# The preparation of the weights as the first job of the expert lane, beside the first attention, in a four-layer transformer kernel

### What does this kernel compute?

```
x = x + tanh(g_xattn[0]) * L0_xattn(layernorm(x), ctx)          # relu of the projections, softmax
x = x + tanh(g_ffn[0])   * L0_ffn(layernorm(x))                 # 8 experts of selu and a gate net, top 2
x = x + tanh(g_xattn[1]) * L1_xattn(layernorm(x), ctx, adj, mask)
x = x + tanh(g_ffn[1])   * L1_ffn(layernorm(x))                 # weights quantised to -1, 0, 1
    # scale = 1 / clip(mean(abs(w)), 1e-5);  wq = clip(round(w * scale), -1, 1) / scale
x = x + tanh(g_xattn[2]) * L2_xattn(layernorm(x), ctx, mask)
x = x + tanh(g_ffn[2])   * L2_ffn(layernorm(x))                 # 8 experts, W + B A (rank 16), top 2
x = x + tanh(g_xattn[3]) * L3_xattn(ctx, ctx, layernorm(x))     # heads tiled 16 times: Wo is summed
x = x + tanh(g_ffn[3])   * L3_ffn(layernorm(x))                 # 16 small experts a head, top 2
```

### What was edited?

The setup stage goes away as a stage of its own. SyncE loads only `ident`, the first context, the first turn's `x` and five small weights ahead of the lanes; the other three turns of `x` are issued behind the 12 DMAs of the first query stack. The preparation becomes a generator `prepare()` that runs as the first job of lane `f` on each engine, interleaved with attention (0, 0) by new `ORDER` strings. ScalarE issues the loads of the other weights, the expert ring behind the setup's own, at most four at a time (`AT_ONCE`), and each piece of the preparation waits for its own weights (`arrived`). It works in three PSUM banks (5 to 7) by pieces of 512 columns. The weights that are read only there lie in buffers that attention (0, 0) does not use. Attention (1, 0) waits on every engine for the end of the preparation and all loads (`ready`). The order strings also differ in later places. A branch of the attention bias that no turn took goes away with its buffer `b1q`, and the context gets a buffer `cr` of its own.

```
-def jobs_of(turns):
-
-    return [(i, a) for a in range(4) for i in range(turns)]
+ATTENTIONS = [(i, a) for a in range(4) for i in range(TURNS)]
+EXPERTS = [(i, n) for n in range(3) for i in range(TURNS)]
...
+def first_then(start, rest):
+
+    yield from start
+    yield from rest
...
-        "a108 f6 a5 f4 a f3 a2 f5 a f9 a6 f7 a4 f4 a19 f2 a2 f2 a5 f3 a4 f4 a4 f4 a7 f3 a6 f2 a4 f6 a8 f3 a6 f4 "
...
+        "a4 f a7 f6 a16 f2 a4 f a2 f a7 f a25 f a5 f a38 f16 a6 f5 a3 f3 a f15 a6 f4 a4 f3 a2 f2 a2 f2 a8 f4 a5 "
...
-        b1q = sb("b1q", [P, 2, NT, S], bf16)
-        cr = b1q[:].rearrange("p n t k -> p (n t k)").bitcast(f32)[:, 0:T].rearrange("p (t d) -> p t d", t=NT)
+        cr = sb("cr", [P, NT, D])
...
+        wo_of = [homes["hT"][:, (6 + e) * F0:(7 + e) * F0] for e in range(2)]
+        wo_of += [tile[:] for tile in (xT[1], xT[2], xT[3], cT[2], cT[3])]
+        wo_of += [acc[:].rearrange("p t d -> p (t d)"), W["l0_wo8"]]
+        wo_sums = [homes["rl"][:, e * P:(e + 1) * P] for e in range(E0)] + [xn[1][:, 0, :]]
...
-        set_up = sem("set_up")
-
-        def end_setup(eng):
-
-            eng.drain().then_inc(set_up, 1)
-            eng.wait_ge(set_up, 5)
+        def loaded(n):
+
+            return sem(f"loaded_{n % AT_ONCE}"), 16 * (n // AT_ONCE + 1)
+
+        def arrived(eng, *names):
+
+            last = {}
+            for name in names:
+                n = SETUP_ORDER.index(name)
+                last[n % AT_ONCE] = max(n, last.get(n % AT_ONCE, 0))
+            for n in last.values():
+                eng.wait_ge(*loaded(n))
+
+        def ready(eng):
+
+            eng.wait_ge(sem("prepared"), 2)
+            for n in range(AT_ONCE):
+                eng.wait_ge(*loaded(N_SETUP + len(LATER_WEIGHTS) - 1 - n))
...
-            pool.wait_ge(sem("setup_loaded"), 16 * len(SETUP_WEIGHTS))
-
-            wo = [W["l0_wo"][:, e, :] for e in range(E0)] + [W["l0_wo8"]]
-            for e in range(E0 + 1):
-                part = [wo[e][:, fc * P:(fc + 1) * P] for fc in range(NC0)]
-                step(pool.tensor_tensor(wo_sum[:, e, :], part[0], part[1], ALU.add))
-                for fc in range(2, NC0):
-                    step(pool.tensor_tensor(wo_sum[:, e, :], wo_sum[:, e, :], part[fc], ALU.add))
-            pool.engine_nop().then_inc(sem("wo_sum"), 1)
-
-            for dst, src in ((l2_bias_q, W["mask0_q"]), (l2_bias_k, W["mask0_k"])):
-                step(pool.tensor_scalar(dst[:], src, 0.0, NEG, ALU.is_equal, ALU.mult))
-            end_setup(pool)
+            pool.memset(vA[:, :, :, DH:DH + 1], 1.0).then_inc(sem("cleared"), 1)
+
+            def prepare():
+
+                for e in range(E0 + 1):
+                    yield
+                    arrived(pool, (*WO_PARTS, "l0_wo8")[e])
+                    part = [wo_of[e][:, fc * P:(fc + 1) * P] for fc in range(NC0)]
+                    step(pool.tensor_tensor(wo_sums[e], part[0], part[1], ALU.add))
+                    for fc in range(2, NC0):
+                        step(pool.tensor_tensor(wo_sums[e], wo_sums[e], part[fc], ALU.add))
+                pool.engine_nop().then_inc(sem("wo_sum"), 1)
+                yield
+                arrived(pool, "mask0_q", "mask0_k")
+                step(pool.tensor_scalar(l2_bias_q[:], W["mask0_q"], 0.0, NEG, ALU.is_equal, ALU.mult))
+                pool.tensor_scalar(l2_bias_k[:], W["mask0_k"], 0.0, NEG, ALU.is_equal, ALU.mult)\
+                    .then_inc(sem("prepared"), 1)
+                yield
+                pool.wait_ge(sem("prepared"), 2)
...
+                if (i, a) == (1, 0):
+                    yield
+                    ready(pool)
...
-            pe.wait_ge(sem("setup_loaded"), 16 * len(SETUP_WEIGHTS))
-
-            for m, (a, b) in enumerate((("l2_a1", "l2_b1"), ("l2_a3", "l2_b3"))):
-                for e in range(E2):
-                    last = pe.matmul(ps[:, 4 * m + e // 2, (e % 2) * H2:(e % 2 + 1) * H2],
-                                     W[a][:, e, :], W[b][:, e, :], start=True, stop=True)
-                last.then_inc(sem("lora"), 1)
-            pe.wait_ge(sem("merged"), 1)
-            for e in range(E2):
-                for hc in range(NH2):
-                    i = NH2 * e + hc
-                    last = pe.matmul(ps[:, i // 4, (i % 4) * P:(i % 4 + 1) * P],
-                                     W["l2_a2"][:, e, hc * P:(hc + 1) * P], W["l2_b2"][:, e, :],
-                                     start=True, stop=True)
-            last.then_inc(sem("lora"), 1)
-
-            pe.wait_ge(sem("merged"), 2)
-            pe.wait_ge(sem("wo_sum"), 1)
-            pe.matmul(bank(4, P), W["ones"], wo_sum[:, 0, :], start=True, stop=True)
-            for e in range(E0):
-                last = pe.matmul(ps[0:E0, 5, 0:P], W["pick"][:, e, :], wo_sum[:, e + 1, :],
-                                 start=e == 0, stop=e == E0 - 1)
-            last.then_inc(sem("colsum"), 1)
-
-            pe.wait_ge(sem("wsum_ready"), 1)
-            pe.matmul(bank(6, 2), W["ones"], wsum[:], start=True, stop=True).then_inc(sem("wabs"), 1)
-            end_setup(pe)
+            pe.wait_ge(sem("first_loaded"), 16 * len(FIRST_WEIGHTS))
+            pe.wait_ge(sem("tg_ready"), 2)
+
+            def prepare():
+
+                for n in range(12):
+                    m, c = divmod(n, 4)
+                    to = bank(5 + n % 3)
+                    if c == 0:
+                        yield
+                        arrived(pe, *(("l2_a1", "l2_b1"), ("l2_a3", "l2_b3"), ("l2_a2", "l2_b2"))[m])
+                    if n >= 3:
+                        yield
+                        pe.wait_ge(sem("merged"), n - 2)
+                    if m < 2:
+                        up, down = (("l2_a1", "l2_b1"), ("l2_a3", "l2_b3"))[m]
+                        for k in range(2):
+                            last = pe.matmul(to[:, k * H2:(k + 1) * H2], W[up][:, 2 * c + k, :],
+                                             W[down][:, 2 * c + k, :], start=True, stop=True)
+                    else:
+                        for k in range(4):
+                            e, hc = divmod(4 * c + k, NH2)
+                            last = pe.matmul(to[:, k * P:(k + 1) * P], W["l2_a2"][:, e, hc * P:(hc + 1) * P],
+                                             W["l2_b2"][:, e, :], start=True, stop=True)
+                    last.then_inc(sem("lora"), 1)
+                yield
+                pe.wait_ge(sem("merged"), 10)
+                pe.wait_ge(sem("wo_sum"), 1)
+                arrived(pe, "ones", "pick")
+                pe.matmul(bank(5, P), W["ones"], wo_sums[0], start=True, stop=True)
+                for e in range(E0):
+                    last = pe.matmul(ps[0:E0, 5, P:2 * P], W["pick"][:, e, :], wo_sums[e + 1],
+                                     start=e == 0, stop=e == E0 - 1)
+                last.then_inc(sem("colsum"), 1)
+                yield
+                pe.wait_ge(sem("merged"), 11)
+                pe.wait_ge(sem("wsum_ready"), 1)
+                pe.matmul(bank(6, 2), W["ones"], wsum[:], start=True, stop=True).then_inc(sem("wabs"), 1)
+                yield
+                pe.wait_ge(sem("prepared"), 2)
...
-            act.wait_ge(sem("setup_loaded"), 16 * len(SETUP_WEIGHTS))
+            act.wait_ge(sem("first_loaded"), 16 * len(FIRST_WEIGHTS))
             act.activation(tg[:], W["g"][:], ACT.Tanh).then_inc(sem("tg_ready"), 1)
-            act.activation(ident_b[:], W["ident"][:], ACT.Copy)
-            end_setup(act)
+            act.activation(ident_b[:], W["ident"][:], ACT.Copy).then_inc(sem("tg_ready"), 1)
+
+            def prepare():
+
+                yield
+                for n in range(N_SETUP):
+                    if n >= AT_ONCE:
+                        yield
+                        act.wait_ge(*loaded(n - AT_ONCE))
+                    name = SETUP_ORDER[n]
+                    if name in WO_PARTS:
+                        e = WO_PARTS.index(name)
+                        to, source = wo_of[e], A["l0_wo"][:, e, :]
+                    else:
+                        to, source = W[name] if name in SETUP_ONLY else W[name][:], A[name]
+                    act.dma_start(to, source).then_inc(sem(f"loaded_{n % AT_ONCE}"), 16)
+                for k in range(RING):
+                    yield
+                    act.wait_ge(*loaded(N_SETUP - RING + k))
+                    expert_in(act, k)
+                for n, name in enumerate(LATER_WEIGHTS, N_SETUP):
+                    if n >= N_SETUP + AT_ONCE:
+                        yield
+                        act.wait_ge(*loaded(n - AT_ONCE))
+                    source = A[name].bitcast(bf16) if WEIGHTS[name][1] == "b" else A[name]
+                    act.dma_start(W[name][:], source).then_inc(sem(f"loaded_{n % AT_ONCE}"), 16)
+                yield
+                act.wait_ge(sem("prepared"), 2)
...
-            dve.wait_ge(sem("setup_loaded"), 16 * len(SETUP_WEIGHTS))
-            for n, name in enumerate(("l1_w1", "l1_w2")):
```

(212 more changed lines are left out.)

22 lines of the change are left out of this document (11 added, 11 removed), and 77 rows, old and new, of the table ORDER.

### Where does the old version spend its time?

One profiled execution on the slowest core, in us unless ns is written; L12 is line 12 of the kernel. 1 busy time (PEld: TensorE's weight loads), 2 busy tenths in 40 slices (PEclk: granted clock), 3 DMA queues, 4 the chain that ended last, 5 costly groups with the idle time before them and its releaser, 6 DMA issues. The chain is left out here.

```text
span 1607.3 us, 20955 instructions
## 1 busy us (share of the span) xinstructions
PE 1195.7 (74%) x7549; PEld 615.7 (38%) x7580; DVE 980.8 (61%) x2724; ACT 757.0 (47%) x1052; POOL 380.2 (24%) x450
## 2 busy tenths in 40 slices
PE   2646796996978879464465738889789898679488
PEld 1413464563545535322131213544444555311212
DVE  2445746666578796786877456464473646663833
ACT  0025373762844546053263425527239333469477
POOL 4504211030212403315021110200100000257275
PEclk9968798997988879656567868999999999779699
DMA  8413122131221312102011010110200000242352
GB/s 262 107 23 71 35 67 59 41 84 36 59 61 53 66 54 60 20 15 53 2 20 20 15 26 2 22 19 2 40 2 1 1 1 1 52 118 94 53 164 73
DMA packets 49222, 78.56 MB, mean 49 GB/s; under 512 B 15056, under 2 KB 34272, under 8 KB 48496
## 3 DMA queue, kind: packets, MB, share of 16 engines
q0 software_dynamic: 18752, 34.69, 9.2%
q1 hardware_dynamic: 25616, 25.25, 7.5%
q10 hardware_dynamic: 4752, 17.30, 3.7%
HBM read 52.63 MB, written 2.10 MB: 34 GB/s over the span
## 5 line engine op out<-in xcount | busy, mean ns | idle before, releaser
L1479 DVE TENSOR_REDUCE nm<-ps 128x4 f32<-128x1024 f32 x128 | 151.2, 1220 | 69.4 <-PE ps L719 69.0
L909 PEld LDWEIGHTS ps<-l_ring,hT 128*128 128x128 f32 x1152 | 151.1, 202 | 57.2 <-issue 52.6
L519 POOL DMA_DIRECT2D kS<-kp x144 | 81.4, 573 | 383.1 <-PE ps L748 381.1
L719 PE MATMUL ps<-kS,qS 48*128 48x256 bf16 x768 | 90.6, 335 | 104.4 <-DVE nm L1476 39.1
L1701 DVE SCALAR_TENSOR_TENSOR hT<-ex,rl 128x512 f32<-128x512 f32 x144 | 100.3, 710 | 104.2 <-ACT rl L1255 69.8
L909 PE MATMUL ps<-l_ring,hT 128*128 128x128 f32 x1152 | 156.9, 288 | 8.3 <-DVE y L1667 3.4
L457 POOL TENSOR_TENSOR rstd<-vare,mhalf 128x4 f32<-128x4 f32 x40 | 43.1, 1077 | 500.9 <-DVE vare L1396 458.8
L928 PE MATMUL ps<-xT,l_ring 128*128 128x512 f32 x288 | 158.2, 651 | 1.9 <-DMA l_ring<-in_l_wio 0.9
L1254 ACT ACTIVATE ex<-ps,l_exp_bias 128x512 f32<-128x512 f32 x144 | 99.3, 689 | 122.4 <-PE ps L928 119.4
L1205 ACT ACTIVATE pT<-ps 128x1024 f32<-128x1024 f32 x128 | 128.1, 1025 | 42.3 <-PE ps L748 41.5
L771 PE MATMUL ps<-pT,vA 128*32 128x256 f32 x1536 | 119.6, 439 | 23.1 <-ACT oT L1181 16.7
(11 more groups left out here) (289 smaller groups left out, 2142.0 us busy)
## 6 DMA issues: line engine op xcount, KB each, us to landing
l_ring<-in_l_wio ACTq DMA_DIRECT2D x33, 512.0 KB, 3.6
kS<-kp POOLq DMA_DIRECT2D x144, 64.0 KB, 3.7
qS<-qp SPq DMA_DIRECT2D x144, 64.0 KB
l_ring<-f_gate_rows POOLq DMA_DIRECT2D x32, 256.0 KB, 3.8
kS<-f_gate_rows POOLq DMA_DIRECT2D x32, 256.0 KB, 3.9
w_l_w<-in_l_w SPq DMA_DIRECT2D x3, 1024.0 KB
pT<-in_l_wo SPq DMA_DIRECT2D x1, 2048.0 KB
m<-in_mask_q POOLq DMA_DIRECT2D x4, 512.0 KB, 4.5
```

Of the source, the lines that this page charges most:

```text
L719: last = pe.matmul(bank(sl + g)[:, qt * S:(qt + 1) * S], qS[row:row + KS, j, at:at + P], kS[row:row + KS, j, b * S:(b + 1) * S], start=not ...
L909: last = pe.matmul(bank(7)[:, t * P:(t + 1) * P], hT[:, e % 2, fc, t * P:(t + 1) * P], wo[:, fc * P:(fc + 1) * P], start=fc == 0, stop=fc ...
L1479: ins = dve.tensor_reduce(nm[:, 2 * b:2 * b + 2, :, j].rearrange("p t g -> p g t"), ps[:, sl:sl + 2, :].rearrange("p g (t k) -> p g t k", ...
```

### How long did it take before?

| part of the profile of before | value |
|---|---|
| profiled execution, its own time | 1609.1 us |
| its span | 1607.3 us |
| PE (TensorE matmul) busy | 1195.7 us, 74% |
| PEld (weight load) busy | 615.7 us, 38% |
| DVE (VectorE) busy | 980.8 us, 61% |
| ACT (ScalarE) busy | 757.0 us, 47% |
| POOL (GpSimd) busy | 380.2 us, 24% |
| DMA, mean of the span | 78.56 MB, 49 GB/s |

### Did it help?

Change in run time: -0.58%.

The changed kernel takes 1606.88 us (median of 15 runs, 1597.11 to 1615.52), the kernel before 1616.37 us in the same comparison (15 runs). The ratio is 0.9942 (95% interval 0.9927 to 0.9956): some 9.4 us faster, where 45 us had been forecast.

A forecast was written before the change was run, and what follows sets the result against it. Where the change acts, the transfers and then the chain of one attention were taken to bind. 1615 less 53 (earlier start) plus 8 (delay of the first attention) gave 1570 us, 8 times in 10 between 1554 and 1590.

The forecast's parts named there:

- the forecast allowed 8: First attention: delay by moved setup work, put at 5 to 12 us and entered in the sum as 8 us.
- The start, 53 us earlier: Kernel start: first matmul, needing only the identity and a context, comes at 6 to 9 us instead of 60.63.
- No gain and no loss between issue of the query stack and first score: First attention: big loads run beside the two stacks as x and ring did; no gain counted in the 15 us.
- The preparation delays the attention by 5 to 12 us, half of it fitting into idle time: First attention: half the moved setup work fits idle time, the rest delays it 5 to 12 us, VectorE first.
- What the first attention wins, the end gets: After the first attention: nothing later has an outside clock, so the end gains what that attention ends earlier.
- its sentence on the slower side: Stacks queue behind big loads, pieces wait for late weights, new orders cost some us: 1625 us; 0.03 for slower.

The follow-up runs named there:

- thin loads: Changed kernel with about 3 MB of l2_w3, l2_w2 and l0_wo loads left out, zeros instead: 1596.16 us, ratio 0.9888 to the kernel before.

### Why the forecast of 1570 us was wrong

The main cause, shown by runs: the change starts the first attention 53.4 us earlier, but the setup's work was laid onto the path of that attention and of the next instead of beside it. When most of the traffic, the low-rank pieces (the twelve pieces of `B A` for the weights of L2_ffn), the waits for late weights and the new interleaving were taken away together, the kernel took 1577.70 us, 36.4 us less than before; with all four in place it took 1606.88 us, 9.4 us less. In the changed kernel 30.7 of the 53.4 us were gone by the end of the first attention, where the forecast allowed 8, and 13.3 more by the end, where it allowed nothing.

- **The start, 53 us earlier: right.** The first matmul went from 60.63 to 7.25 us. Of that, 4.9 us were lost again before the query stack was issued. (The query stack is the 12 small transfers that put the query's parts where the score matmuls read them.) The forecast named GpSimd's 9.23 us of clearing but not that VectorE waits for it: its first instruction came at 10.18 us, and the normalisation behind it took 3.75 us instead of 1.12, beside work of GpSimd. Leaving out the low-rank pieces did not change this.
- **No gain and no loss between issue of the query stack and first score: wrong, 12.9 us.** The forecast held that big loads had run beside the stack before, too. They had not: in the kernel before, x and the expert ring (three buffers of expert weights) had been issued by 45 us, the transfer engines stood idle from 52.0 to 60.6 us, and between 72.3 and 88.0 us they were busy for 0.60 of the time at 90 GB/s, with the two stacks. That could be read before the change: TensorE's wait of 14.68 us was the price of the stack without bulk traffic. After it the share was full and the stretch took 28.5 us instead of 15.65. With about 3 MB of loads left out it took 20.9 us, and the kernel gained 8.7 us. The Trainium skill says, in "DMA: Bandwidth & Descriptors", section "Issuing engines are not separate DMA queues", that transfers started by different engines run on the same 16 DMA engines and interleave. The runs agree: SyncE's stack took 28.5 us beside ScalarE's loads and 20.9 us with 3 MB of them left out.
- **The preparation delays the attention by 5 to 12 us, half of it fitting into idle time: too small.** From first score to the attention's end it took 56.5 us instead of 43.6, 12.9 us more, on top of the stack's 12.9 and the 4.9 ahead of it. Of the 12.9 us, 7.2 were the low-rank pieces: without them the stretch was 49.3 us and the kernel 7.3 us faster. So the first attention ended 22.7 us earlier, where the forecast had 45.
- **What the first attention wins, the end gets: true of the lead, false of the change.** A lead once won did pass on: leaving out the 3 MB of loads moved the first attention's end by 9.1 us and the total by 8.7. But the change had brought two more costs that lie behind the first attention, and the forecast's sum had neither. The first is a new gate: the attention of the second turn (the next two batches) waits on every engine for the last weight of layer 3, and ScalarE issues 30 such loads in its program order, four at a time, so that the last is issued at 118.44 us, 9.6 us after the first attention's end. With the old interleaving VectorE stood 7.4 us for it. Freed of the gate, the lead at the second attention was 23.9 us instead of 16.1, and the kernel took 1594.06 us instead of 1600.68. ScalarE's own wait of 12.7 us, which the profile puts down to such a load, was hardly a cost: it idled 11.4 us at that place without the loads in the way, too, for TensorE.
- **The second is the new interleaving, and it cost the changed kernel little.** The order strings say in which order each engine takes its steps of attentions and experts. On the changed kernel the middle of the span (first attention's end to the last attention of layer 2) is 12.3 us longer with the new strings than with the old and the rest behind it 8.5 us shorter; the net, about 3 us, is within the intervals of the times. Put on the kernel before alone, the new order strings made it 13.1 us slower (ratio 1.0081, 1.0055 to 1.0106): 19.2 us longer in the middle, 6.2 us shorter behind it. The forecast had them only in its sentence on the slower side.
- **What stays open.** Of the 13.3 us lost behind the first attention, some 7 are the gate's and 3 the strings', each with an interval of 5 to 6 us to either side; the rest is open. Also with all four taken away the lead falls from 43.2 us at the fourth attention to 33.4 at the end, 6 of it by the last experts of layer 0; the medians put the end at 36.4, and part of the fall may be that the trace of the kernel before is of an unusually short execution (1609.1 us, median 1616.37). With the old interleaving alone, one query stack in that stretch took 16.0 us from issue to score (432.73 to 448.75) where it had taken 12.7 (448.15 to 460.83); why was not tried. Which places in the new order strings cost, why the normalisation took 3.75 us, and whether the lower mean clock of the middle (0.83 for 0.85) is cause or consequence of the waits, was not tried either.

### What carries over to other kernels?

A setup stage that is moved beside the first job is only hidden if it leaves that job's narrowest resource alone: look at what the critical transfer had around it before, not only at what it took, and price a stack of small transfers beside bulk loads as a wait of its own. When a join at the end of a setup is replaced by a later one, list what the new one waits for; weights of the last layer don't belong in the gate of the second job. A wait in a profile that names a load can be idle time that the engine had anyway: compare it with the same instruction's wait before the change. A new static interleaving is a change of its own: time it with and without the rest of the change, as its price need not be the same in both.

### What did the runs show of the hardware that was not expected?

- A full busy share of the DMA engines said little of the bytes here. Between 20 and 30 us it was 1.01 at 419 GB/s in the kernel before, with bulk loads alone, and from 23.8 to 52.3 us it was 1.03 at 191 GB/s in the kernel after, with the stacks among the loads; with thin loads it was still 0.98 from 23.8 to 44.7 us at 112 GB/s.
- TensorE's clock mattered little in the first attention. Its stretch from first score to end took 49.3 us at a mean granted clock of 0.70 and 48.75 us at 0.96, with the same 296 matmuls in both; the two kernels differ in 3 MB of loads, the late weights and the later order strings.
- The four instructions that normalise a turn's `x` on VectorE took 1.12 us in the kernel before, where GpSimd was idle, and 3.75 us in the kernel after, beside four of GpSimd's casts and additions. The cause was not tried.
